# Moving the direct transfers of a gather/scatter pipeline from GpSimd's queue to SyncE's, and cutting three VectorE operations into pieces of 128 elements

**Trace summary.** How to read it: one execution, slowest core, us unless ns; L and a number is a source line. 1 busy time by engine, 2 the same in 40 slices (tenths; PEclk the granted TensorE clock), 3 DMA queues, 4 the chain that set the end, 5 groups by cost and what they waited for, 6 DMA issues and landing times.

```text
span 1583.8 us, 26916 instructions
## 1 busy us (share of the span) xinstructions
PE 1177.5 (74%) x6932; PEld 898.7 (57%) x6932; DVE 1343.1 (85%) x4833; ACT 1108.9 (70%) x2805; POOL 1200.3 (76%) x1239
## 2 busy tenths in 40 slices
PE   1677777778788788888888888888888888882001
PEld 1344444445455677767777776776777777761000
DVE  7999999999998589999999999999999999980003
ACT  3777777777777568788787888878888888861001
POOL 7777777777777777777777777677777777777775
PEclk9999999998999779999999999999999999985555
DMA  6455555555554444455444544445433444331110
GB/s 150 107 159 158 159 159 159 159 159 159 159 143 147 109 117 127 138 163 157 138 138 142 167 150 138 148 146 167 132 117 130 149 155 130 104 125 58 44 44 18
DMA packets 101474, 210.98 MB, mean 133 GB/s; under 512 B 28594, under 2 KB 40855, under 8 KB 95211
## 3 DMA queue, kind: packets, MB, share of 16 engines
q1 hardware_dynamic: 56432, 136.41, 27.6%
q0 software_dynamic: 44976, 73.86, 17.6%
HBM read 110.55 MB, written 103.51 MB: 135 GB/s over the span
## 4 chain that ended last, share of the span: by engine, by line
POOL 74%; issue 22%; DMA 1%; DVE 1%; PE 0%; ACT 0%; POOLq 0%; SPq 0%; ACTq 0%; DVEq 0%
POOL G L496 48%; POOL out L539 24%; POOL ends L508 1%; POOL G L531 1%; DMA ends<-G 1%; DMA G<-edge_rows 0%; DMA xf<-in_x,dstg 0%; PE v_ps L800 0%; DMA srci<-in_src 0%; ACT L975 0%; DVE DX L1383 0%; DVE frec L1384 0%; POOL DX L552 0%; POOL out L563 0%; DVE hid L1412 0%
## 5 line engine op out<-in xcount | busy, mean ns | idle before, releaser
L539 POOL DMA_INDIRECT out<-G,scati x392 | 400.6, 1022 | 124.8 <-issue 118.5
L496 POOL DMA_INDIRECT G<-in_x,srci x392 | 383.7, 979 | 121.5 <-issue 119.2
L496 POOL DMA_INDIRECT G<-in_x,dstg x392 | 382.7, 976 | 119.4 <-issue 119.1
L821 ACT ACTIVATE DO<-DX,dnm 128x64 f32<-128x64 f32 x800 | 195.7, 334 | 0.0
L1080 DVE SCALAR_TENSOR_TENSOR DO<-DO,drs,bp_b 128x64 f32<-128x64 f32 x800 | 164.3, 281 | 0.0
L676 PEld LDWEIGHTS tp<-wq_s,DO 65*128 65x128 f32 x784 | 108.6, 208 | 68.3 <-ACT DO L866 44.1
L676 PE MATMUL tp<-wq_s,DO 65*128 65x128 f32 x784 | 118.7, 299 | 30.6 <-ACT DO L866 30.2
L598 PE MATMUL tp<-ident,aug_s 128*97 128x128 f32 x392 | 78.6, 332 | 63.1 <-DVE aug_s L1177 59.1
L1298 DVE TENSOR_TENSOR_SCAN rec<-factors,hid 128x256 f32<-128x256 f32 x196 | 120.1, 675 | 5.5
L598 PE MATMUL tp<-ident,z 128*128 128x128 f32 x400 | 70.3, 309 | 62.5 <-DVE z L1113 62.5
L598 PEld LDWEIGHTS tp<-ident,z 128*128 128x128 f32 x400 | 53.1, 157 | 104.4 <-DVE z L1113 57.6
(11 more groups left out here) (279 smaller groups left out, 3160.9 us busy)
## 6 DMA issues: line engine op xcount, KB each, us to landing
states<-rec SPq DMA_DIRECT2D x49, 528.0 KB
X<-ends SPq DMA_DIRECT2D x49, 512.0 KB
DX<-in_x SPq DMA_DIRECT2D x48, 512.0 KB, 6.8
ends<-G POOLq DMA_DIRECT2D x24, 1024.0 KB
out<-OUTS SPq DMA_DIRECT2D x96, 256.0 KB
XD<-ends SPq DMA_DIRECT2D x49, 256.0 KB
edge_rows<-OUTE SPq DMA_DIRECT2D x49, 256.0 KB, 2.7
G<-edge_rows POOLq DMA_DIRECT2D x24, 512.0 KB, 3.9
```

The costliest lines, as they stand in the source:

```text
L496: pool.indirect_dma_start(G[:, b % GR * XT + t, :], None, x, bass.IndirectOffsetOnAxis(ap=table[:, j:j + 1], axis=0))\
L539: pool.indirect_dma_start(out, bass.IndirectOffsetOnAxis(ap=scati[:, j:j + 1], axis=0), G[:, g * XT + t, :], None, bounds_check=last_row, ...
L821: ins = act.activation(DO[d % DR][:, t, :], DX[d % DR][:, t, :], ACT.Relu, bias=dnm[d % 2][:, t:t + 1])
```

**Starting point.**

| what | value |
|---|---|
| time, median of 3 (lowest to highest) | 1586.69 us (1584.06 to 1587.82) |
| profiled execution: its time / its span | 1585.53 us / 1583.8 us |
| busy in the span: PE, DVE, ACT, POOL | 74%, 85%, 70%, 76% |
| share of the chain that ended last: POOL | 74% |
| share of that chain: "issue" | 22% |
| scan of 256 elements (L1298), 196 times | 675 ns each |
| product `z2e` (L1200) and product `HB` (L1191), 512 elements | 687 and 685 ns each |

**Reference program.**

```python
h = relu(layernorm(x))                       # every node
q, k, v = heads(ln1(h) @ Wq + bq), heads(ln1(h) @ Wk + bk), heads(ln1(h) @ Wv + bv)
e = heads(edge_attr @ We)
alpha = sum(q[dst] * (k[src] + e), -1) / sqrt(C)
a = segment_softmax(alpha, dst)              # over the edges of one target
agg = segment_sum(a * (v[src] + e), dst)
out = agg @ Wp + bp + h
result = x + gelu(ln2(out) @ W1 + b1) @ W2 + b2 + out
```

**Change tried.** GpSimd keeps the indirect transfers alone. The stores of pairs (`keep_pair`) and the fetches of rows (`fetch_rows`) are now issued by SyncE, at places in its program that are fixed per node block and per step; its loops are unrolled for that. The slots of `G` for fetched rows are shifted by one (`(p + 1) % GR`), so that the first fetches go into slots that the last gathered block does not use. On VectorE the scan of a step stands in 8 pieces of 128 elements in place of 4 of 256, and the products `HB` and `z2e` in 4 pieces of 128 in place of one of 512.

```diff
@@ -305,6 +305,8 @@
         ea_main = eattr[0:PF * EPP, :].rearrange("(p t) c -> p t c", t=EPP)
         ea_last = eattr[PF * EPP:E, :].rearrange("(p t) c -> p t c", p=1)
 
+        NP = (B + 1) // 2
+        NODE_PAIRS = NB // 2
         ECUT = PF // 16 * 16
         LCUT = LASTP // 16 * 16
 
@@ -338,6 +340,16 @@
                     else:
                         ob = out[bass.ds(d * ROWS, ROWS), :].rearrange("(p j) c -> p j c", j=NT)
                         sp.dma_start(ob[:, t], tiles(OUTS[:, c, :])).then_inc(stored[c], 16)
+
+            def keep_pair(p):
+                a, z = 2 * p, min(2 * p + 2, B)
+                listed = sum(min(2 * q + 2, B) - 2 * q for q in range(p % 2, p + 1, 2))
+                sp.wait_ge(gathered[p % 2], 16 * XT * listed)
+                if p:
+                    sp.wait_ge(ends_stored, 16 * p)
+                g = a % GR * XT
+                sp.dma_start(ends[:, a * XT:z * XT, :], G[:, g:g + (z - a) * XT, :])\
+                  .then_inc(ends_stored, 16)
 
             def load_ends(b, par, pair, first=False):
                 sp.wait_ge(ends_stored, 16 * pair + 16)
@@ -426,8 +438,13 @@
                 load_nodes(d)
             for d in range(NB - DR):
                 load_nodes(d + DR)
+                if d == 0:
+                    keep_pair(0)
                 store_nodes(d)
+                if d % 2:
+                    keep_pair(d // 2 + 1)
             store_nodes(NB - 4)
+            keep_pair(NODE_PAIRS - 1)
             for b in range(2):
                 load_ends(b, b, b // 2, first=True)
                 load_attributes(b, b, first=True)
@@ -451,19 +468,34 @@
             load_ends(2, 0, 1)
             load_attributes(2, 0)
             load_ends(3, 1, 1)
-            step(0, 0, 2, rows=False)
-            step(1, 1, 2, rows=False)
-            CUT = FULL_EA - 3
-            with sp.Fori(1, CUT // 2) as k:
-                step(2 * k, 0, k + 2)
-                step(2 * k + 1, 1, k + 2)
-            for s in range(CUT // 2 * 2, CUT // 2 * 2 + 2):
-                step(s, s % 2, (s + 4) // 2, full=s + 3 < FULL_EA)
-            with sp.Fori(CUT // 2 + 1, (B - 5) // 2) as k:
-                step(2 * k, 0, k + 2, full=False)
-                step(2 * k + 1, 1, k + 2, full=False)
+            def fetch_rows(p):
+                g, n = (p + 1) % GR, min(2 * p + 2, B) - 2 * p
+                sp.wait_ge(rows_stored, 16 * (2 * p + n))
+                if p >= GR:
+                    sp.wait_ge(scattered[g], 16 * 2 * ET * (p // GR))
+                else:
+                    sp.wait_ge(ends_stored, 16 * (NP - 2 + min((p + 1) // 2, 2)))
+                sp.dma_start(G[:, g * XT:g * XT + n * ET, :],
+                             edge_rows[:, 2 * p * ET:(2 * p + n) * ET, :]).then_inc(rows_in[g], 16)
+
+            keep_at = {11 * (p - NODE_PAIRS) // 5: p for p in range(NODE_PAIRS, NP - 2)}
+            LAST = 11 * (NP - 2 - NODE_PAIRS) // 5
+            keep_at.update({LAST: NP - 2, LAST + 1: NP - 1})
+            fetch_at = {LAST - 1: (0,), LAST + 1: (1, 2), LAST + 2: (3,)}
+            for p in range(GR, NP):
+                at = min(max(LAST + 3 + 10 * (p - GR) // 9, 2 * p + 4), B + 1)
+                fetch_at[at] = fetch_at.get(at, ()) + (p,)
+            for s in range(B - 5):
+                step(s, s % 2, (s + 4) // 2, full=s + 3 < FULL_EA, rows=s >= 2)
+                for p in fetch_at.get(s, ()):
+                    fetch_rows(p)
+                if s in keep_at:
+                    keep_pair(keep_at[s])
             for s in range(B - 5, B + 2):
-                step(s, s % 2, (s + 4) // 2, x=s + 4 < B, ea=s + 3 < B, full=False, targets=s < B, states=s < B)
+                step(s, s % 2, (s + 4) // 2, x=s + 4 < B, ea=s + 3 < B, full=False,
+                     targets=s < B, states=s < B)
+                for p in fetch_at.get(s, ()):
+                    fetch_rows(p)
 
 
         @block.gpsimd
@@ -482,8 +514,6 @@
             pool.iota(rowbase[:, :], [[0, 1]], base=-1, channel_multiplier=B,
                       allow_small_or_imprecise_dtypes=True).then_inc(built, 1)
 
-            NP = (B + 1) // 2
-
             def gather_block(b):
                 for t in range(XT):
                     table, j = (srci, b * ET + t) if t < ET else (dstg, b * ET + t - ET)
@@ -491,48 +521,26 @@
                         pool.wait_ge(srcs_listed, 3 * 16)
                     if b == 0 and t == ET:
                         pool.wait_ge(dsts_listed, 3 * 16)
-                    if b % 2 == 0 and t == ET and b:
-                        keep_pair(b // 2 - 1)
                     pool.indirect_dma_start(
                         G[:, b % GR * XT + t, :], None, x,
                         bass.IndirectOffsetOnAxis(ap=table[:, j:j + 1], axis=0))\
                         .then_inc(gathered[b // 2 % 2], 16)
 
-            def keep_pair(p):
-                a, z = 2 * p, min(2 * p + 2, B)
-                listed = sum(min(2 * q + 2, B) - 2 * q for q in range(p % 2, p + 1, 2))
-                pool.wait_ge(gathered[p % 2], 16 * XT * listed)
-                if p:
-                    pool.wait_ge(ends_stored, 16 * p)
-                g = a % GR * XT
-                pool.dma_start(ends[:, a * XT:z * XT, :], G[:, g:g + (z - a) * XT, :])\
-                    .then_inc(ends_stored, 16)
-
             for b in range(B):
                 if b >= GR and b % 2 == 0:
                     pool.wait_ge(ends_stored, 16 * (b // 2 - 1))
                 gather_block(b)
-            keep_pair(NP - 1)
 
             for c in range(NCH):
                 pool.wait_ge(stored[c], 16 * (NB + 1))
-            pool.wait_ge(ends_stored, 16 * NP)
             pool.wait_ge(tabled, 1)
             last_row = pool.to_reg(N - 1)
 
             def pairs_size(p):
                 return min(2 * p + 2, B) - 2 * p
 
-            def fetch_rows(p):
-                g, n = p % GR, pairs_size(p)
-                pool.wait_ge(rows_stored, 16 * (2 * p + n))
-                if p >= GR:
-                    pool.wait_ge(scattered[g], 16 * 2 * ET * (p // GR))
-                pool.dma_start(G[:, g * XT:g * XT + n * ET, :],
-                               edge_rows[:, 2 * p * ET:(2 * p + n) * ET, :]).then_inc(rows_in[g], 16)
-
             def scatter_rows(p):
-                g = p % GR
+                g = (p + 1) % GR
                 pool.wait_ge(rows_in[g], 16 * (p // GR + 1))
                 for t in range(pairs_size(p) * ET):
                     j = 2 * p * ET + t
@@ -541,10 +549,8 @@
                         G[:, g * XT + t, :], None, bounds_check=last_row, oob_is_err=False)\
                         .then_inc(scattered[g], 16)
 
-            fetch_rows(0)
-            for p in range(1, NP - 1):
-                fetch_rows(p)
-                scatter_rows(p - 1)
+            for p in range(NP - 3):
+                scatter_rows(p)
 
             pool.wait_ge(state_stored[0], 16 * (B // 2 + 1))
             pool.wait_ge(state_stored[1], 16 * (B // 2))
@@ -556,15 +562,14 @@
             pool.indirect_dma_start(xf[:, :], None, x,
                                     bass.IndirectOffsetOnAxis(ap=dstg[:, 0:1], axis=0))\
                 .then_inc(f_in, 16)
-            scatter_rows(NP - 2)
-            fetch_rows(NP - 1)
-            scatter_rows(NP - 1)
+            for p in range(NP - 3, NP):
+                scatter_rows(p)
             pool.wait_ge(f_row, 1)
             pool.indirect_dma_start(out, bass.IndirectOffsetOnAxis(ap=fixi[:, 1:2], axis=0),
                                     frow[:, 5, :], None, bounds_check=N - 1, oob_is_err=False)\
                 .then_inc(f_out, 16)
             for g in range(GR):
-                pool.wait_ge(scattered[g], 16 * ET * sum(pairs_size(p) for p in range(g, NP, GR)))
+                pool.wait_ge(scattered[g], 16 * ET * sum(pairs_size(p) for p in range((g - 1) % GR, NP, GR)))
             pool.wait_ge(f_out, 16)
 
 
@@ -1188,8 +1193,11 @@
                    .then_inc(rsd_ready, 1)
 
             def residuals(b, par):
-                dve.tensor_tensor(HB[par][:, :, :], aug_d[par][:, :, 0:C], wide(rs[par][:, RX], C),
-                                  ALU.mult).then_inc(h_ready, 1)
+                rx = rs[par][:, RX]
+                for t in range(0, ET, 2):
+                    ins = dve.tensor_tensor(HB[par][:, t:t + 2, :], aug_d[par][:, t:t + 2, 0:C],
+                                            wide(rx[:, t:t + 2], C), ALU.mult)
+                ins.then_inc(h_ready, 1)
 
             def o_variances(s):
                 dve.wait_ge(o_stats, s + 1)
@@ -1197,8 +1205,11 @@
                    .then_inc(o_var, 1)
 
             def z_second(s, par):
-                dve.tensor_tensor(tiles(z2e[:, :]), OE[par][:, :, :], wide(rs[1 - par][:, RO], C),
-                                  ALU.mult).then_inc(z2e_ready, 1)
+                ro = rs[1 - par][:, RO]
+                for t in range(0, ET, 2):
```

(7 more changed lines are left out.)

**Effect.** Change in run time: -2.9%.

The changed kernel takes 1539.79 us (median; 1537.41 to 1545.38) against 1586.2 us before: a ratio of 0.9713, 95% interval 0.9683 to 0.9744. That is faster, by 46 us, inside the forecast range of 1515 to 1551 us. The profiled execution has a span of 1536.4 us, 47.4 us less than before.

The account below looks back on a forecast made before the run. GpSimd's queue of indirect transfers was taken to set the end, with VectorE in slack. From 1586.7 us, minus 49 for issues, turn and fetch wait, plus 3 for late issues, minus 8 for shorter scatters: about 1532 us, range 1515 to 1551.

Parts of the forecast that it names:

- The moved issues: GpSimd's queue: 25 issues of pair stores (14.5 us) and 25 fetches (14.7 us) leave it, 29 us less.
- The turn from gathers to scatters: GpSimd, between gathers and scatters: 7.0 us waiting for a store and 10.0 us from last gather to first scatter go.
- waited for the last fetch: GpSimd's queue: a wait of about 3 us for the final fetch of rows goes too.
- The pieces' help to GpSimd: GpSimd's scatters: from 1.02 us in the mean nearer to 0.97; 8 us of about 20 counted, the least certain term.
- The pieces' price on VectorE: VectorE's steps: cut scan and products cost 0.6 to 1.7 us a step, 30 to 83 us in all, inside its slack.
- What is given back: SyncE's queue: about 3 us lost to a fetch or store issued a little late, as SyncE goes by VectorE's steps.
- The feared path to a slower kernel: SyncE's fixed order: steps stretched over 2 us delay last fetches about 100 us, ending near 1590 us; chance of slower 0.04.

**Why the prediction came out right, and which of its terms did not.**

**Main cause.** The kernel is as long as GpSimd's queue of 1,176 indirect transfers, which stand 0.30 us apart with hardly any other idle time, while VectorE had slack. What leaves that queue shortens the kernel. Moving the 50 direct issues to SyncE alone gave 1544.24 against 1583.23 us (39 us less). Cutting VectorE's scan and two products into pieces alone gave 1555.84 us (27 us less). Both together lost about 20 us again, as SyncE issued one fetch too late (GpSimd stood still for 14.6 us); with that fetch one step earlier the kernel took 1520.27 us. The 46 us that the changed kernel gained, to 1539.79 us, are the sum of these three: 39 + 27 - 20.

**The moved issues: right, and their size nearly so.** The prediction took 29 us of issues off GpSimd's queue. The groups that took 14.7 and 14.5 us are gone, and GpSimd's chain shortened by as much.

**The turn from gathers to scatters: half right.** The prediction counted 10.0 us between the last gather and the first scatter and 7.0 us of a store's landing shortly before. The 10.0 us were real: a scatter now follows the last gather after 0.30 us. The 7.0 us were not. They were read from the chain of waits, where a transfer that lasts longest gets a line even when the engine works through it; GpSimd's timeline shows gathers 1.25 us apart in just that stretch. The 10.0 us also held issues already counted in the 29: its waits were 1.94, 3.12 and 3.30 us, 8.4 in sum. With these and the 2.7 us waited for the last fetch, issues and turn come to 29.2 + 8.4 + 2.7 = 40 us in place of the 49 predicted; the moved issues alone gave 39.

**The pieces' help to GpSimd: right in kind, far too small.** The prediction allowed 8 us, from scatters alone. It was 28 us: scatters fell from 1022 to 989 ns and gathers from 979 to 959. What holds a transfer up can be seen one by one. GpSimd and VectorE in the kernel before, by the timeline:

```profile
1040.23 1.39 POOL L539 DMA_INDIRECT out<-G,scati  x1 [0.30 <-issue]
...
1043.20 0.97 POOL L539 DMA_INDIRECT out<-G,scati  x1 [0.31 <-issue]
...
1047.03 1.05 POOL L539 DMA_INDIRECT out<-G,scati  x1 [0.30 <-issue]
1048.38 1.44 POOL L539 DMA_INDIRECT out<-G,scati  x1 [0.30 <-issue]
...
1393.17 0.97 POOL L539 DMA_INDIRECT out<-G,scati  x1 [0.30 <-issue]
```

```profile
1040.09 0.68 DVE L1191 TENSOR_TENSOR HB<-aug_d,rs 128x512 f32<-128x512 f32 x1
...
1042.05 2.01 DVE L1275 TENSOR_TENSOR hid<-v_ps,share 128x512 f32<-128x512 f32 x2
...
1046.61 2.44 DVE L1298 TENSOR_TENSOR_SCAN rec<-factors,hid 128x256 f32<-128x256 f32 x4
...
1393.39 0.68 DVE L1200 TENSOR_TENSOR z2e<-OE,rs 128x512 f32<-128x512 f32 x1
```

The scatter at 1048.38, under the scan, takes 1.44 us. The one at 1043.20 stands under an operation of 1.09 us and takes its plain 0.97: that one reads one of its inputs from PSUM, the scan reads both from SBUF. Over the scatters from 1040 to 1420 us the lengthening comes to about 18 us, each put down to the operation that it overlaps longest: 9.3 us lie at the scan, 4.7 at `HB` and 2.9 at `z2e`, and 0.7 us at the 512-element operations with an input in PSUM, most of it in one scatter that started under the scan.

What counts is the operation that runs when the scatter starts. From 1040 to 1420 us, 27 scatters started while a whole `HB` or `z2e` had been running for 0.1 us or more, as the one at 1040.23. Each of them ended 0.84 to 0.86 us after the end of that product, so that the more of it was left, the longer the scatter took. Under 22 others such a product began later, at the earliest 0.03 us before the scatter; they took 0.97 to 0.99 us, as the one at 1393.17. Of 25 scatters that started under the product from PSUM none took over 0.99 us. A piece of `HB` or `z2e` lasts 0.28 us in place of 0.69 and so leaves less to wait for. After the change, under the scan in pieces:

```profile
1045.01 1.04 POOL L547 DMA_INDIRECT out<-G,scati  x1 [0.30 <-issue]
1046.36 0.97 POOL L547 DMA_INDIRECT out<-G,scati  x1 [0.30 <-issue]
```

```profile
1044.22 2.63 DVE L1309 TENSOR_TENSOR_SCAN rec<-factors,hid 128x128 f32<-128x128 f32 x8
```

The scan as a whole lasts longer, 2.63 against 2.44 us, but these scatters, which start under it, take 1.04 and 0.97 us. Over the same stretch, 1040 to 1420 us, the lengthening fell from 18 to about 5 us. The node stage is the control: its operations were not cut, and gathers in it (10 to 520 us) took 971 and 963 ns before and 965 and 962 after, while those of the edge stage (600 to 1000 us) fell from 989 and 997 to 953 and 951. The Trainium skill, page "SBUF — State Buffer", section "Who interferes with whom", says that an instruction of VectorE with two inputs in SBUF contends with an instruction of GpSimd that reads SBUF, and one with at most one such input, outside that engine's 2-port modes, does not. The traces agree: up to 0.47 us more for a scatter under the scan, at most 0.02 under the product from PSUM. The same section infers that a `tensor_tensor` does not hold up the making of descriptors; for these indirect transfers it did (1040 ns in the mean with whole operations, 989 with pieces, at the same issues), and the measurement decides. What is held up stands near the start of a transfer, as the 22 scatters show; that it is the reading of indices was not tried.

**The pieces' price on VectorE: about right.** The prediction estimated 0.6 to 1.7 us a step. It was 0.82 us (17.42 to 18.24), and VectorE's end moved by 35 us, inside its slack. Without the moved issues the pieces cost a little less, 0.58 us (17.42 to 18.00); why was not pursued.

**What is given back: much too small.** The prediction allowed 3 us for a transfer that SyncE issues late. New waits of 14.6 and 7.7 us appeared. They stand at fixed places of SyncE's program, behind VectorE's steps; with steps 0.76 us longer than those of whole operations (18.24 against 17.48), SyncE reached the second fetch at 1031.85 us, where with whole operations it did at 1015.72 us and no scatter waited. So the pieces brought 27 us alone and about 6 on top of the moved issues (ratios 0.9751 and 0.9713, whose intervals overlap). The slack that counted was not the 99.7 us at VectorE's end but the time from a fetch to its first scatter. The feared path to a slower kernel, steps stretched by over 2 us with all late fetches at the end, was right in its mechanism; it struck at the first fetches, once, and cost 15 us.

**The sum.** The forecast of 1532 us lay 8 us below the measured 1539.79. Issues and turn gave 40 us in place of 49, the shorter transfers 28 in place of 8, and the new waits took 22 in place of 3: 40 + 28 - 22 = 46 us. The total came near because the errors, -9, +20 and -19 us, nearly cancelled, and that was luck: none of the three terms had its size, though the issues within the first had.

**What to carry to other kernels.**

Where one engine's queue of descriptor-making transfers is the whole length of a kernel, take out of it first what another queue can issue, and then look for operations of other engines that hold it up: compare the spread of one transfer's duration (0.97 or 1.44 us) with what VectorE runs when it starts. A transfer moved into an in-order queue inherits the waits that stand before it in the program, so compare its place with the time at which its user wants it, at the first use as well as at the last. And before a wait from the chain is counted as a gain, look in the timeline whether its engine was idle.

**What the runs showed of the hardware that was not expected.**

Cutting VectorE's operations made GpSimd faster by more than expected: scatters of 1040 ns beside a whole scan of 4 x 256 and products of 512 elements took 989 ns beside pieces of 128, while the pieces cost VectorE 0.76 us a step (17.48 to 18.24). Two whole products, `HB` and `z2e`, held a scatter up only where they were already running when it started (kernel before, 1040 to 1420 us): it then ended 0.84 to 0.86 us after the product's end, and one that began under it left it at 0.97 to 0.99 us. In the node stage, the uncut product of two inputs in SBUF still lengthens some gathers to 1.4 or 1.5 us; cutting it was not tried.
